# A masked attention layer: x split in SBUF and turned over by SP's transfers, two tiles projected at once at the end

### What is the reference?

```python
qkv = (x @ w_qkv).reshape(b, n, 3, H, hd).transpose(2, 0, 3, 1, 4)
q, k, v = (qkv[0], qkv[1], qkv[2])
attn = jnp.einsum('bhnd,bhmd->bhnm', q, k) * scale
attn = jnp.where(attn_mask[None, None] == 0, -jnp.inf, attn)
attn = jax.nn.softmax(attn, axis=-1)
o = jnp.einsum('bhnm,bhmd->bhnd', attn, v).transpose(0, 2, 1, 3).reshape(b, n, d)
o = o @ w_proj + b_proj
mu = jnp.mean(o, axis=-1, keepdims=True)
var = jnp.mean(jnp.square(o - mu), axis=-1, keepdims=True)
ln = (o - mu) * jax.lax.rsqrt(var + LN_EPS) * ln_gamma + ln_beta
return _layernorm(x + o + ln)          # over the last axis
```

### Which lines change?

x is no longer transposed by TensorE. ScalarE and GpSimd split a pair of x tiles into float16 halves in SBUF (one pair in each group, for the next batch), and four transposing transfers per batch, issued by SP in units 3 and 4 of the batch's last group, write `xt`. The last scaling of the second layer norm moves from GpSimd to ScalarE, with a shift that GpSimd computes. In the last four groups the second tile of a pair projects into the free bank of the scores, and the residuals of the last batch are all loaded at once into `p32`, the buffer of the probabilities. At the start x is loaded ahead of the weights.

```diff
-ORDER = [("Q1", 0, 12), ("V0", 0, 48), ("V1", 0, 48), ("P0", 0, 4), ("O1", 0, 4), ("P0", 4, 9), ("XT", 0, 1), ("P0", 9,
-         13), ("XT", 1, 2), ("XT", 2, 3), ("XT", 3, 4), ("Q0", 0, 12), ("K0", 0, 12), ("K1", 0, 12), ("P1", 0, 13),
-         ("O0", 0, 4)]
+ORDER = [("Q1", 0, 12), ("V0", 0, 48), ("V1", 0, 48), ("P0", 0, 4), ("O1", 0, 4), ("P0", 4, 13), ("Q0", 0, 12),
+         ("K0", 0, 12), ("K1", 0, 12), ("P1", 0, 9), ("O0", 0, 4), ("P1", 9, 13)]
+SPLIT_ACT, SPLIT_POOL = 8, 10
+XT_UNIT = [3, 3, 4, 4]
...
-        x_in = sb("x_in", [P, T // 2, 2, D], F32)
-        xt_hi = sb("xt_hi", [P, KC, N], F16)
-        xt_lo = sb("xt_lo", [P, KC, N], F16)
+        x_in = sb("x_in", [P, 2, D], F32)
+        x_split = sb("x_split", [P, T // 2, 2, 2, D], F16)
+        xt = sb("xt", [P, T, 2, KC, P], F16)
...
+        x_last = p32[:, :, :].rearrange("p t (two d) -> p (t two) d", two=2)
+        x_first = p32[:, :, :].rearrange("p t (two d) -> p t two d", two=2)
...
+        def proj_bank(g, i):
+            return scores[0][:, 0:CH] if known(g) and g >= GROUPS and i == 1 else proj[:, :]
...
             for t in range(T // 2):
-                sp.dma_start(x_in[:, t, :, :], x_pairs[t, :, :, :]).then_inc(x_in_loaded[t], 16)
-                sp.dma_start(w_in[:, t, :], w_qkv[t * P:(t + 1) * P, :]).then_inc(w_loaded, 16)
+                sp.dma_start(x_first[:, t, :, :], x_pairs[t, :, :, :]).then_inc(x_first_loaded[t], 16)
+            for kc in range(KC):
+                sp.dma_start(w_in[:, kc, :], w_qkv[kc * P:(kc + 1) * P, :]).then_inc(w_loaded[kc], 16)
...
+            def turn_x(g, p):
+                wait_alone(sp, x_lo_done, batch(g + 1) * (T // 2) + (p + 1))
+                if not known(g) or g >= 0:
+                    wait_alone(sp, side_ready, side_done(g, "V1"))
+                sp.dma_start_transpose(xt[:, 2 * p:2 * p + 2, :, :, :].rearrange("p t h k n -> p (t h k) n"),
+                                       x_split[:, p, :, :, :].rearrange("p t h d -> p (t h d)")
+                                       ).then_inc(x_turned[p // 2], 16)
+            for p in range(T // 2):
+                turn_x(FIRST_GROUP, p)
...
                 for u in range(UNITS):
+                    for p in range(T // 2):
+                        if u == XT_UNIT[p] and not (known(g) and g == FIRST_GROUP):
+                            transposing(sp, g, lambda: turn_x(g, p))
...
+                    if i == 0 and kind == NEXT_FIRST:
+                        wait_alone(pe, x_turned[0], batch(g + 1) * 32 + 32)
+                    if i == 0 and kind == "K1":
+                        wait_alone(pe, x_turned[1], batch(g + 1) * 32 + 32)
...
+                    if known(g) and g >= GROUPS:
+                        pe.wait_ge(min_done, heads(GROUPS, 0, 0))
+                        pe.wait_ge(summed, projected(g, half) - (1 if g > GROUPS or half else 0))
+                    else:
+                        wait_alone(pe, summed, projected(g, half))
...
+            def split(g):                                   # ScalarE, slot 8
+                wait_alone(act, x_turned[1], batch(g) * 32 + 32)
+                wait_alone(act, x_in_loaded, g * 16 + 16)
+                nc.scalar.activation(x_split[:, pair(g), :, HI, :], x_in[:, :, :], ACT.Copy).then_inc(x_hi_done, 1)
...
+            def last_norm(g, i):                            # ScalarE
+                wait_alone(act, shifted, projected(g, i) + 1)
+                nc.scalar.activation(residual(g, i), residual(g, i), ACT.Identity, bias=shift2[:, i:i + 1],
+                                     scale=norm2[:, i:i + 1]).then_inc(out_ready, 1)
...
+                    if g == GROUPS and i == 0:
+                        act.wait_ge(lo_done, heads(GROUPS, 0, 0))
+                        for t in range(T):
+                            act.dma_start(x_last[:, t, :], x_tiles[(B - 1) * T + t, :, :]).then_inc(x_last_loaded[t], 16)
...
-                    nc.gpsimd.tensor_scalar(xr, xr, mv2[:, i, 0:1], norm2[:, i:i + 1], ALU.subtract, ALU.mult
-                                            ).then_inc(out_ready, 1)
+                    nc.gpsimd.tensor_scalar(shift2[:, i:i + 1], mv2[:, i, 0:1], norm2[:, i:i + 1], -1.0, ALU.mult, ALU.mult
+                                            ).then_inc(shifted, 1)
...
+            def split(g):                                   # GpSimd, slot 10
+                wait_alone(pool, x_hi_done, g + PAIRS + 1)
+                nc.gpsimd.tensor_tensor(x_split[:, pair(g), :, LO, :], x_in[:, :, :], x_split[:, pair(g), :, HI, :],
+                                        ALU.subtract).then_inc(x_lo_done, 1)
```

More of the change, by code:

```diff
@@ L29 @@
 BIAS_LO = 32
-ORDER = [("Q1", 0, 12), ("V0", 0, 48), ("V1", 0, 48), ("P0", 0, 4), ("O1", 0, 4), ("P0", 4, 9), ("XT", 0, 1), ("P0", 9,
-         13), ("XT", 1, 2), ("XT", 2, 3), ("XT", 3, 4), ("Q0", 0, 12), ("K0", 0, 12), ("K1", 0, 12), ("P1", 0, 13),
-         ("O0", 0, 4)]
+ORDER = [("Q1", 0, 12), ("V0", 0, 48), ("V1", 0, 48), ("P0", 0, 4), ("O1", 0, 4), ("P0", 4, 13), ("Q0", 0, 12),
+         ("K0", 0, 12), ("K1", 0, 12), ("P1", 0, 9), ("O0", 0, 4), ("P1", 9, 13)]
 SIDE = list(dict.fromkeys(kind for kind, lo, hi in ORDER if kind[0] in "QKVO"))
-BEFORE_XT = [kind for kind, lo, hi in ORDER[:ORDER.index(("XT", 0, 1))] if kind in SIDE][-1]
-AFTER_XT = SIDE[SIDE.index(BEFORE_XT) + 1]
 NEXT_READY = [kind for kind in SIDE if kind in ("Q0", "K0", "K1")][-1]
-LENGTH = {"Q1": 12, "V0": 48, "V1": 48, "O1": 4, "Q0": 12, "K0": 12, "K1": 12, "O0": 4, "P0": 13, "P1": 13, "XT": 4}
-COST = {"Q": 9, "V": 2.5, "O": 5, "K": 9, "P": 9, "X": 0}
+NEXT_FIRST = [kind for kind in SIDE if kind in ("Q0", "K0", "K1")][0]
+LENGTH = {"Q1": 12, "V0": 48, "V1": 48, "O1": 4, "Q0": 12, "K0": 12, "K1": 12, "O0": 4, "P0": 13, "P1": 13}
+COST = {"Q": 9, "V": 2.5, "O": 5, "K": 9, "P": 9}
 FIRST_GROUP, LAST_GROUP = -1, GROUPS + PAIRS
@@ L62 @@
 TAKE_DVE = {"Q1": 6, "V0": 10, "V1": 12, "O1": 14, "Q0": 22, "K0": 29, "K1": 29, "O0": 30}
[L63 to L68, removed]
+SPLIT_ACT, SPLIT_POOL = 8, 10
+XT_UNIT = [3, 3, 4, 4]
+NORM_SLOTS = [{"stats": 19, "aggr": 20, "eps": 20, "add": 20, "power": 21, "scale": 23, "sum": 24, "stats2": 27,
+               "aggr2": 28, "eps2": 28, "power2": 29, "shift": 29, "out": 30},
+              {"stats": 30, "aggr": 33, "eps": 33, "add": 34, "power": 35, "scale": 34, "sum": 38, "stats2": 38,
+               "aggr2": 41, "eps2": 41, "power2": 43, "shift": 43, "out": 44}]
 def known(g):
@@ L182, in attention_block @@
         norm2 = sb("norm2", [P, 2], F32)
+        shift2 = sb("shift2", [P, 2], F32)
         minus_half = sb("minus_half", [P, 1], F32)
@@ L208, in attention_block @@
         w_hi_ready, w_ready, mask_ready = sem("w_hi_ready"), sem("w_ready"), sem("mask_ready")
-        x_in_loaded, x_res_loaded, stored = sems("x_in_loaded", T // 2), sems("x_res_loaded", 2), sems("stored", 2)
+        x_first_loaded, x_in_loaded = sems("x_first_loaded", T // 2), sem("x_in_loaded")
+        x_hi_done, x_lo_done, x_turned = sem("x_hi_done"), sem("x_lo_done"), sems("x_turned", 2)
+        x_res_loaded, stored = sems("x_res_loaded", 2), sems("stored", 2)
+        x_last_loaded = sems("x_last_loaded", T)
         s_ready, min_done, exp_done = sem("s_ready"), sem("min_done"), sem("exp_done")
@@ L249, in normalised, with last_tile, residual @@
             return g * (UNITS // NORM_UNITS) + u // NORM_UNITS
+        def proj_bank(g, i):
+            return scores[0][:, 0:CH] if known(g) and g >= GROUPS and i == 1 else proj[:, :]
+        def last_tile(g, i):
+            return 2 * (g - GROUPS) + i if known(g) and g >= GROUPS else None
+        def residual(g, i):
+            tile = last_tile(g, i)
+            return x_res[:, i, :] if tile is None else x_last[:, tile, :]
         def projected(g, i):
@@ L295, in _ @@
             pe.wait_ge(ident_ready, 1)
[L297 to L313, removed]
             def side_matmul(g, kind, i):
-                if kind == "XT":
-                    transposing(pe, g, lambda: transposes(g, i))
-                    return
                 if not active(g, kind):
@@ L334, in side_matmul @@
                     t = half * 4 + c
-                    rows, w = (xt_hi, xt_hi, xt_lo)[part], (w_hi, w_lo, w_hi)[part]
-                    mm = nc.tensor.matmul(bank[:, c * P:(c + 1) * P], rows[:, k, t * P:(t + 1) * P], w[:, k, OF_V, pair(g), :],
+                    rows, w = (HI, HI, LO)[part], (w_hi, w_lo, w_hi)[part]
+                    mm = nc.tensor.matmul(bank[:, c * P:(c + 1) * P], xt[:, t, rows, k, :], w[:, k, OF_V, pair(g), :],
                                           start=(i == 0), stop=(i % 12 == 11), skip_group_check=True)
                 else:
[L339 to L342, removed]
                     k, part = i // 3, i % 3
-                    w, xt = (w_hi, w_hi, w_lo)[part], (xt_hi, xt_lo, xt_hi)[part]
+                    if part == 0 and known(g) and g < 0 and kind == NEXT_FIRST:
```

(95 more changed lines are left out.)

12 lines of the change are left out of this document (4 added, 8 removed).

### What did one profiled run look like?

How to read it: one execution, slowest core, us unless ns; L and a number is a source line. 1 busy time by engine, 2 the same in 40 slices (tenths; PEclk the granted TensorE clock), 3 DMA queues, 4 the chain that set the end, 5 groups by cost and what they waited for, 6 DMA issues and landing times.

```text
span 3237.3 us, 120659 instructions
## 1 busy us (share of the span) xinstructions
PE 3056.4 (94%) x42624; PEld 1909.3 (59%) x42624; DVE 2265.5 (70%) x4371; ACT 2553.9 (79%) x3723; POOL 2719.2 (84%) x1543
## 2 busy tenths in 40 slices
PE   6989999999999999999999999999999999999984
PEld 3555656656666656656656656656656566656652
DVE  5556777676776767767777776767767777777764
ACT  5887888788887878878787887878878788888870
POOL 3668989798998979979898997979979898898994
PEclk9999999999999999999999999999999999999997
DMA  7999999999999999999999999999999999999992
GB/s 205 193 178 195 214 191 221 185 217 200 206 219 185 218 190 213 217 187 216 189 215 206 204 215 185 218 193 212 218 181 216 195 215 206 199 218 191 217 203 71
DMA packets 2187660, 648.94 MB, mean 200 GB/s; under 512 B 2135379, under 2 KB 2135379, under 8 KB 2187605
## 3 DMA queue, kind: packets, MB, share of 16 engines
q1 hardware_dynamic: 2133604, 548.02, 91.7%
q10 hardware_dynamic: 54000, 100.16, 9.6%
HBM read 77.60 MB, written 33.55 MB: 34 GB/s over the span
## 4 chain that ended last, share of the span: by engine, by line
POOL 60%; issue 29%; PE 3%; SPq 2%; DMA 2%; DVE 1%; ACT 1%; POOLq 1%; ACTq 0%; DVEq 0%
POOL p_split L718 49%; POOL x_res L737 4%; POOL x_res L728 4%; SPq L278 2%; POOL norm L734 2%; POOL norm L731 2%; DMA pt<-p_split 2%; PE proj L365 1%; PE side L347 1%; PE scores_a L383 1%; POOLq L717 0%; ACT p L475 0%; PE side L336 0%; ACT p_split L488 0%; DMA x_in<-in_x 0%
## 5 line engine op out<-in xcount | busy, mean ns | idle before, releaser
L718 POOL TENSOR_TENSOR p_split<-p,p_split 128x1024 f16<-128x1024 f32 x1024 | 2172.0, 2139 | 453.6 <-ACT p_split L488 451.7
L475 ACT ACTIVATE p<-p,row_min 128x1024 f32<-128x1024 f32 x1024 | 1168.2, 1142 | 128.8 <-DVE row_min L612 124.7
L488 ACT ACTIVATE p_split<-p 128x1024 f16<-128x1024 f32 x1024 | 1052.2, 1048 | 215.3 <-DMA pt<-p_split 212.3
L612 DVE CUSTOM_DVE_ANT_0 p<-scores_a,mask_q 128x1024 f32<-128x1024 f32 x512 | 625.8, 1222 | 469.1 <-PE scores_b L383 449.7
L404 PE MATMUL pv_bank<-v_both,pt 128*128 128x64 f16 x8192 | 834.1, 194 | 21.7 <-DMA pt<-p_split 19.7
L405 PE MATMUL pv_bank<-v_both,pt 128*128 128x64 f16 x8192 | 834.6, 194 | 0.0
L406 PE MATMUL pv_bank<-v_both,pt 128*128 128x64 f16 x8192 | 834.6, 194 | 0.0
L404 PEld LDWEIGHTS pv_bank<-v_both,pt 128*128 128x128 f16 x8192 | 744.0, 99 | 117.1 <-issue 34.7
L405 PEld LDWEIGHTS pv_bank<-v_both,pt 128*128 128x128 f16 x8192 | 733.1, 99 | 83.2 <-issue 4.4
L406 PEld LDWEIGHTS pv_bank<-v_both,pt 128*128 128x128 f16 x8192 | 733.6, 99 | 0.0
L612 DVE CUSTOM_DVE_ANT_0 p<-scores_b,mask_q 128x1024 f32<-128x1024 f32 x512 | 624.2, 1219 | 4.0 <-POOL p_split L718 0.9
(11 more groups left out here) (68 smaller groups left out, 5079.7 us busy)
## 6 DMA issues: line engine op xcount, KB each, us to landing
x_res<-in_x ACTq DMA_DIRECT2D x128, 256.0 KB, 3.4
out<-x_res ACTq DMA_DIRECT2D x128, 256.0 KB, 3.4
x_in<-in_x ACTq DMA_DIRECT2D x63, 512.0 KB, 4.6
pt<-p_split SPq DMA_TRANSPOSE x1024, 4.8
pt<-in_adj SPq DMA_DIRECT2D x8, 512.0 KB, 9.7
ot<-in_L_gnn_w_qkv SPq DMA_DIRECT2D x4, 768.0 KB, 8.8
x_in<-in_x SPq DMA_DIRECT2D x4, 512.0 KB, 7.5
ot<-in_L_gnn_w_proj SPq DMA_DIRECT2D x4, 256.0 KB, 7.1
```

What stands on the lines that cost most here:

```text
L475: nc.scalar.activation(p32[:, slot, :], p32[:, slot, :], ACT.Exp, bias=row_min[:, slot:slot + 1], scale=-1.0, accum_out=row_sum[:, head:he ...
L488: nc.scalar.activation(p_split[:, head % RING, HI, :], p32[:, head % RING, :], ACT.Copy).then_inc(hi_done, 1)
L612: nc.vector.tensor_tensor_reduce(out=p32[:, slot, :], in0=scores[ab][:, :], in1=mask_q[:, u, :], scale=-SCALE, scalar=3.0e38, op0=ALU.add, ...
L718: nc.gpsimd.tensor_tensor(p_split[:, slot, LO, :], p32[:, slot, :], p_split[:, slot, HI, :], ALU.subtract).then_inc(lo_done, 1)
```

### How long did it take before?

| | |
|---|---|
| time, median of 3 runs | 3241.94 us (3240.92 to 3241.96) |
| the profiled execution's own time | 3239.09 us |
| its span | 3237.3 us |
| PE busy | 3056.4 us (94%) |
| POOL busy | 2719.2 us (84%) |
| ACT busy | 2553.9 us (79%) |
| DVE busy | 2265.5 us (70%) |
| transposing transfers p_split to pt | 1024, median 4.8 us from issue to landing |

### Faster or slower?

The kernel needs nearly the same time, 0.28% less.

The changed kernel takes 3231.68 us (median of seven, 3229.45 to 3234.64) against 3241.94 us before; the ratio is 0.9972 with a 95% interval of 0.9963 to 0.9982. The gain is 10 us. The profiled execution's span went from 3237.3 to 3229.8 us.

A forecast was written before the change was run, and what follows sets the result against it. The prediction took TensorE to bound the steady part, with SP's queue limiting the gain: 3242 - 75 (loop) - 22 (end) = about 3145 us, 8 in 10 between 3080 and 3230, chance of faster 0.84.

The forecast's parts named there:

- TensorE bounds the steady part, and the hole at x is its loss: Steady loop: TensorE busy 2723.46 of 2800 us, its idle time mostly in one hole per batch where x is turned over.
- Four more transfers cost 11 us of SP's queue; a batch goes from 202 us toward 191 and ends 5 us shorter: Steady loop, SP's queue: four added transfers per batch cost 11 us; 5 us saved per batch of some 202 us.
- A transfer takes 2.8 us of the queue: SP's queue in the steady loop: one transfer issued in (2800 - 303.6) / 887 = 2.8 us, an estimate.
- the prediction's own floor of 191 us: Steady loop: a batch cannot fall below about 68 x 2.8 = 191 us of SP's queue.
- the 75 us saved over fifteen batches: Steady loop: the forecast's total gain from turning x by transfers, 5 us in each of fifteen batches.
- Q0 and K1 will wait some microseconds for x: Each batch's first projections: x's four transfers go out behind a nearly never idle queue, so some microseconds of waiting remain.
- The way to the other side: SP's queue: each transfer takes 3.1 us instead of 2.8, a batch 211 us, the time about 3330 us; slower given 0.11.
- GpSimd and ScalarE stay off the limit: Side engines: GpSimd loses 266.3 us of normalisation and gains 137 us of subtractions; ScalarE gains some 70 us, staying off the limit.
- Two banks save 22 us at the end: Last 77 us: with two banks, projections and normalisations overlap instead of taking turns, saving 22 us.
- The start is even: Start of the kernel: taken as neither gaining nor losing time.

### Why the prediction missed in the steady loop and came out near at the end

The main cause of the measured outcome: the path of the transposing transfers (SP's issue, the DMA engines, the landing) was nearly full (with the change SP's queue waited for work in only 84.6 of 2800 us), so four more transfers of x in each batch cost as much as turning x over on TensorE had cost. With x's four transfers left out a batch took 184.3 us and the kernel 3078.0 us. Beyond that, a batch with the old turnover took 10.25 us more (194.56 us) and one with the four transfers 10.32 us more (194.63 us). That it is the load on the path, and not the lateness of x, was shown in two ways. With the four kept, but writing a buffer that nobody reads, so that nothing waited for x, the kernel took 3240.0 us, and 3250.3 us with the same four spread over the groups. With the probabilities' transfers halved and x's four left in their place it took 3065.1 us (one run). The gain of 10 us is the end's, for the start, the loop and the last batch all got a little longer: the end's two banks and early loads alone, in the kernel before, gave 3233.0 us (3243.5 us beside it without them).

- **TensorE bounds the steady part, and the hole at x is its loss.** This held. With x's turnover left out, TensorE was busy for 2560.65 of 2580 us at a clock of 1.00; when the probabilities' transfers were halved, the groups without x kept their 46.1 us, so they are TensorE's own.
- **Four more transfers cost 11 us of SP's queue; a batch goes from 202 us toward 191 and ends 5 us shorter.** This is the step that failed. The 202 us were the span divided by sixteen, with the start (45 us) and the end (93 us after the last minimum) in it. The loop's own batch was 194.56 us, and by the prediction's own floor of 191 us at most 3.6 us of it were to be had; in place of the 75 us saved over fifteen batches, the loop came out 4.1 us longer. And the queue's rest was not spare: around one batch's hole 15.1 us of it lay in 55 us, and 5.2 us in the 140 us ahead of them, so most of it goes with the hole. Without x's transfers a batch of 184.3 us left the queue 8.5 us of rest, less than the 11 us that the four need.
- **A transfer takes 2.8 us of the queue.** With batches of 194.56 us the stretch of 2800 us holds 921 transfers, not 887, so without the waits the price was 2.71 us; with the change the stretch holds 978, and the price rose to (2800 - 84.6) / 978 = 2.78 us. The old batch is thus 173.5 us of transfers and 21.1 us of the queue's waits, the new one 188.8 and 5.9 us. Over the 184.3 us of a batch without x's transfers, the transfers' own time makes up 4.5 us of the loss; the other 5.9 us are rest that the queue still had.
- **Q0 and K1 will wait some microseconds for x.** They did, 5.9 us in each batch. That was read as a cost of lateness beside the queue's room, but it is one form of the same load: with nobody waiting for x, TensorE waited 75.5 us for probabilities in the stretch in which it had waited 75.6 us for x.
- **The way to the other side.** It was named as the transfer getting dearer, 3.1 us for 2.8. That is the mechanism that was met, but smaller, 2.78 us for 2.71, and on a base that was too high. Its sum does not follow either: nine microseconds more in each of fifteen batches would give 3377 us, not 3350.
- **GpSimd and ScalarE stay off the limit.** GpSimd lost 91 us of its busy time (129 by the prediction, which had no term for the 33.8 us of the shift), ScalarE gained 70, and the loop moved with neither.
- **Two banks save 22 us at the end.** From the last product with v to the end it went from 72.9 to 50.0 us, but that the number fits is luck. With the two banks and the early loads alone, in the kernel before, that stretch was 60.8 us, 12.1 us shorter; the other 10.8 us came with the rest of the change, probably with the scaling on ScalarE. And the last probabilities were used up 6.3 us later after the last minimum, beside the eight loads of the residuals; the prediction had no term for that.
- **The start is even.** It lost 3.5 us. The sum by the two traces is 3.5 (start) + 4.1 (loop, 3.1 of it in its first two batches) + 1.5 (last batch) + 6.3 (landing) - 22.9 (end) = -7.5 us, the difference of the spans.

On price, the Trainium skill, "DMA: Bandwidth & Descriptors", section "Latency and other measured facts", states 261 GB/s as the effective rate of a DMA transpose with a middle dimension that is not contiguous; by it these 524,288 bytes would take an estimated 2.0 us and 68 would leave some 30% of the batch free. The trace does not agree: one in 2.78 us of the queue's time is 189 GB/s, beside other traffic that takes some 10% of the DMA engines' time, and the measurement decides.

What stays open: whether SP's issue or the DMA engines behind it set the price. Transfers of half the size were issued in 1.232 us, nearly all of them alike, and the full ones in 2.47 us on average, which is twice that. But the full ones scatter from 1.6 to 4.2 us, and among the halved transfers the full-sized ones of x were issued in 1.83 us (median). So SP can issue a full one faster than 2.47 us, which speaks for something behind the queue; it was not separated. Nor was it tried how much of the 5.9 us in a batch that the queue still waits, for GpSimd's low halves, a deeper ring of probabilities would give back: by their price under this load, 68 transfers alone fill 188.8 us of the 194.6. The scaling moved to ScalarE and the loads of the start were not tried alone either.

### What carries over to other kernels?

Before work is moved from a busy engine to a transfer queue, count the queue's own time in the steady loop: its waits over a whole period, the spacing of its issues under load, and the period read off the trace from one repeat to the next, not the span divided by the repeats. A rest of the queue that falls into the very hole to be closed is not spare, for it goes with the hole. Where a consumer waits for a late transfer, ask whether the transfer is late or the path is loaded: transfers that nobody reads tell the two apart. And a number that fits can hide two misses, so each term is worth a run of its own.

### What was not expected of the hardware?

A second buffer for x was not free on TensorE: with addresses that depend on the batch a group took 47.3 us instead of 46.1, the probabilities' transfers being halved in both kernels. (The same edit spread x's transfers, let one tile of the mask serve all and let gamma stand for beta; their part was not separated.) With eight loads of 256 KB beside the last transposing transfers, the longest landing among these went from 7.3 to 11.3 us, and the stretch from the last minimum to the last product with v from 20.5 to 26.8 us. And the clock followed the waiting: the granted clock was 1.00 (2.4 GHz) over 2580 us without x's transfers and 0.98 with them, a mean in which the stretches behind the waits lie lower (0.83 over the 20 us around one hole with unread transfers).
